# Differential attention: adding the scaled second map to the first by GpSimd and an accumulating transfer in SBUF

### What does this kernel compute?

```python
attn1 = jax.nn.softmax(jnp.einsum('bhqd,bhkd->bhqk', q1, k1) / scale, axis=-1)
attn2 = jax.nn.softmax(jnp.einsum('bhqd,bhkd->bhqk', q2, k2) / scale, axis=-1)
lam = lambda_param.reshape(1, NUM_HEADS, 1, 1)
out = jnp.einsum('bhqk,bhkd->bhqd', attn1 - lam * attn2, v)
```

### What was edited?

The second map is no longer transposed. GpSimd multiplies all of it by the coefficient, with `tensor_scalar` in two pieces (the last three quarters, then the first). It adds the first quarter to the first map itself, and issues a transfer from SBUF to SBUF that adds the other three quarters (128 x 1536 f32) to the first map. VectorE no longer scales or adds; it copies the first transposed quarter of every tile (before: of three in four), and its reciprocals are split and moved. TensorE transposes the first map alone; quarter 0 waits for GpSimd's addition, quarter 1 for the transfer. One `meet` group is moved to after turn 1.

```diff
-DVE_READS = [(t, 0) for t in (0, 2, 3)]
-DVE_JOINS = [0, 1, 3]
+DVE_READS = [(t, 0) for t in range(TPB)]
+SENT = S // 4
...
             def turn(i, t, n):
-                added = n == 1 or n == 0 and t in DVE_JOINS
...
+                if n == 0:
+                    pe.wait_ge(joined, i * 4 + t + 1)
+                elif n == 1:
+                    pe.wait_ge(summed[t], i * 16 + 16)
...
                 for c in range(4):
                     at = (4 * n + c) * P
-                    last = pe.matmul(p_t[n % 2][:, c, :], p[t][0][:, at:at + P], ident[:, :], start=True, stop=added,
-                                     is_transpose=True)
-                    if not added:
-                        last = pe.matmul(p_t[n % 2][:, c, :], p[t][1][:, at:at + P], ident[:, :], start=False, stop=True,
-                                         is_transpose=True)
+                    last = pe.transpose(p_t[n % 2][:, c, :], p[t][0][:, at:at + P], ident[:, :])
...
             def step(i, t):
...
-                if t % 2 == 0 and met:
-                    meet(met[0], met[1] // 2, 2)
                 if old:
                     turn(*old, 0)
...
                 if t % 2 == 0 and met:
+                    meet(met[0], met[1] // 2, 2)
                     meet(met[0], met[1] // 2, 3)
...
             def exp(i, t, m):
                 act.wait_ge(lifted, (i * 4 + t) * 4 + 2 * m + 2)
+                if m == 0 and t % 2 == 0 and (not isinstance(i, int) or i):
+                    act.wait_ge(kept, i * 2 - 2 + t // 2 + 1)
+                    act.wait_ge(coefs, i * 8 - 8 + 2 * t + 4)
...
-                if last and last[1] in DVE_JOINS:
-                    dve.wait_ge(coefs, (last[0] * 4 + last[1]) * 3 + 2)
-                    p1, p2 = (p[last[1]][m][:, 0:S // 4] for m in range(2))
-                    dve.scalar_tensor_tensor(p1, p2, coef[:, 0:1], p1, ALU.mult, ALU.add).then_inc(joined, 1)
...
             def scale(i, h, t):
...
-                g1, g23 = slice(S // 4, HALF), slice(HALF, S)
-                g = slice(S // 4 if t in DVE_JOINS else 0, HALF)
-                pool.tensor_tensor(p[t][1][:, g], p[t][1][:, g], coef[:, 0:1].broadcast_to([P, g.stop - g.start]), ALU.mult).then_inc(coefs, 1)
-                pool.wait_ge(coefs, 3 * n + 3)
-                pool.tensor_tensor(p[t][0][:, g1], p[t][0][:, g1], p[t][1][:, g1], ALU.add).then_inc(scaled, 1)
-                pool.tensor_tensor(p[t][1][:, g23], p[t][1][:, g23], coef[:, 0:1].broadcast_to([P, HALF]), ALU.mult).then_inc(scaled, 1)
+                pool.tensor_tensor(coef[:, t:t + 1], coef1[:, :], recip[:, t:t + 1], ALU.mult).then_inc(coefs, 1)
+                pool.wait_ge(coefs, 2 * n + 2)
+                stand(pool, passed)
+                pool.tensor_scalar(p[t][1][:, SENT:S], p[t][1][:, SENT:S], coef[:, t:t + 1], 1.0, ALU.mult, ALU.mult).then_inc(scaled, 1)
+                pool.tensor_scalar(p[t][1][:, 0:SENT], p[t][1][:, 0:SENT], coef[:, t:t + 1], 1.0, ALU.mult, ALU.mult).then_inc(scaled, 1)
+                pool.wait_ge(scaled, 2 * n + 1)
+                stand(pool, passed)
+                pool.dma_start(p[t][0][:, SENT:S], p[t][1][:, SENT:S], accum_op=ALU.add).then_inc(summed[t], 16)
+                pool.wait_ge(scaled, 2 * n + 2)
+                pool.tensor_tensor(p[t][0][:, 0:SENT], p[t][0][:, 0:SENT], p[t][1][:, 0:SENT], ALU.add).then_inc(joined, 1)
```

More of the change, by code:

```diff
@@ L523, in attend @@
         sums = sb("sums", [P, TPB, 2])
-        recip = sb("recip", [P, TPB, 2])
+        recip = sb("recip", [P, TPB])
         coef1 = sb("coef1", [P, 1])
-        coef = sb("coef", [P, 1])
+        coef = sb("coef", [P, TPB])
         keep = sb("keep", [P, 2, 2])
@@ L536, in attend @@
         q_in = [sem(f"q_in{t}") for t in range(TPB)]
-        scores, lifted, expd, recipd, coefs, scaled = map(sem, ("scores", "lifted", "expd", "recipd", "coefs", "scaled"))
-        joined = sem("joined")
+        scores, lifted, expd, coefs, scaled, joined = map(sem, ("scores", "lifted", "expd", "coefs", "scaled", "joined"))
+        recipd = sem("recipd")
+        summed = [sem(f"summed{t}") for t in range(TPB)]
         turned, read_dve, read_act, av_done, o_read, folded, o_ready, kept = map(
@@ L751, in step @@
             def step(i, t):
-                here, last, old, met, left = (tile_of(i, t, b) for b in (0, 1, TURN, MEET, LEAVE))
+                here, last, old, left = (tile_of(i, t, b) for b in (0, 1, TURN, LEAVE))
                 if here:
@@ L760, in step @@
                     lift(i, t, 1)
[L761 to L766, removed]
                 if last:
-                    if t % 2 and met:
-                        dve.wait_ge(kept, met[0] * 2 + met[1] // 2 + 1)
                     dve.wait_ge(expd, (last[0] * 4 + last[1]) * 2 + 2)
-                    dve.reciprocal(recip[:, last[1], :], sums[:, last[1], :]).then_inc(recipd, 1)
+                    lt = last[1]
+                    dve.reciprocal(recip[:, lt:lt + 1], sums[:, lt, 1:2]).then_inc(recipd, 1)
                 if here:
                     lift(i, t, 2)
-                if last and last[1] in DVE_JOINS:
-                    dve.wait_ge(coefs, (last[0] * 4 + last[1]) * 3 + 2)
-                    p1, p2 = (p[last[1]][m][:, 0:S // 4] for m in range(2))
-                    dve.scalar_tensor_tensor(p1, p2, coef[:, 0:1], p1, ALU.mult, ALU.add).then_inc(joined, 1)
                 if t % 2 and left:
@@ L785, in step @@
                        .then_inc(o_ready, 1)
+                if t % 2 and old:
+                    j = old[1] // 2
+                    dve.wait_ge(expd, (old[0] * 4 + 2 * j + 1) * 2 + 2)
+                    if not isinstance(old[0], int) or old[0]:
+                        dve.wait_ge(o_ready, old[0] * 2 + j - 1)
+                    dve.reciprocal(keep[:, j, :], sums[:, 2 * j:2 * j + 2, 0]).then_inc(kept, 1)
                 if here:
@@ L814, in scale @@
                 pool.tensor_tensor(coef1[:, :], sums[:, t, 0:1], lamb[:, bass.ds(h, 1)], ALU.mult).then_inc(coefs, 1)
-                pool.wait_ge(coefs, 3 * n + 1)
+                pool.wait_ge(coefs, 2 * n + 1)
                 pool.wait_ge(recipd, n + 1)
-                pool.tensor_tensor(coef[:, :], coef1[:, :], recip[:, t, 1:2], ALU.mult).then_inc(coefs, 1)
-                pool.wait_ge(coefs, 3 * n + 2)
-                g1, g23 = slice(S // 4, HALF), slice(HALF, S)
-                g = slice(S // 4 if t in DVE_JOINS else 0, HALF)
-                pool.tensor_tensor(p[t][1][:, g], p[t][1][:, g], coef[:, 0:1].broadcast_to([P, g.stop - g.start]), ALU.mult).then_inc(coefs, 1)
-                pool.wait_ge(coefs, 3 * n + 3)
-                pool.tensor_tensor(p[t][0][:, g1], p[t][0][:, g1], p[t][1][:, g1], ALU.add).then_inc(scaled, 1)
-                pool.tensor_tensor(p[t][1][:, g23], p[t][1][:, g23], coef[:, 0:1].broadcast_to([P, HALF]), ALU.mult).then_inc(scaled, 1)
+                pool.tensor_tensor(coef[:, t:t + 1], coef1[:, :], recip[:, t:t + 1], ALU.mult).then_inc(coefs, 1)
[8 more added lines that the diff above has]
+                pool.tensor_tensor(p[t][0][:, 0:SENT], p[t][0][:, 0:SENT], p[t][1][:, 0:SENT], ALU.add).then_inc(joined, 1)
             with pool.Fori(0, B) as b:
```

### What did one profiled run look like?

How to read it: one execution, slowest core, us unless ns; L and a number is a source line. 1 busy time by engine, 2 the same in 40 slices (tenths; PEclk the granted TensorE clock), 3 DMA queues, 4 the chain that set the end, 5 groups by cost and what they waited for, 6 DMA issues and landing times. The chain is left out here.

```text
span 4975.7 us, 119871 instructions
## 1 busy us (share of the span) xinstructions
PE 4863.8 (98%) x36176; PEld 3726.3 (75%) x36176; DVE 3656.6 (73%) x7302; ACT 3397.9 (68%) x4858; POOL 2759.3 (55%) x2779
## 2 busy tenths in 40 slices
PE   8999799999999999999999999999998999999998
PEld 6888577777777777777777777777776999998766
DVE  4444699999999999999999999999995322321115
ACT  3333599999999999999999999999995211111111
POOL 3222477887778877788777777778772000000110
PEclk9999899999999999999999999999999999998999
DMA  8665221112111221122111211121113001004977
GB/s 282 201 204 195 79 60 43 45 42 59 42 45 42 55 46 45 43 47 55 44 43 43 59 42 45 43 60 43 44 42 96 34 30 38 34 30 142 281 219 279
DMA packets 418607, 412.81 MB, mean 83 GB/s; under 512 B 123123, under 2 KB 330995, under 8 KB 412416
## 3 DMA queue, kind: packets, MB, share of 16 engines
q1 hardware_dynamic: 381184, 365.72, 26.1%
q0 software_dynamic: 16256, 21.30, 1.7%
q10 hardware_dynamic: 21120, 25.17, 1.5%
HBM read 281.50 MB, written 160.71 MB: 89 GB/s over the span
## 5 line engine op out<-in xcount | busy, mean ns | idle before, releaser
L714 ACT ACTIVATE attend_p<-attend_p,attend_nmax 128x2048 f32<-128x2048 f32 x1024 | 2057.0, 2009 | 187.5 <-DVE attend_p L748 187.5
L644 PE MATMUL attend_p_t<-attend_ident,attend_p 128*128 128x128 f32 x8192 | 1654.2, 278 | 10.1 <-ACT attend_aT L708 2.7
L622 PE MATMUL attend_p_s<-attend_k,attend_q 128*128 (+1 forms) x4096 | 1461.6, 438 | 23.8 <-DMA attend_q<-qd 21.5
L644 PEld LDWEIGHTS attend_p_t<-attend_ident,attend_p 128*128 128x128 f32 x8192 | 1061.2, 140 | 491.1 <-ACT attend_aT L708 239.2
L748 DVE TENSOR_SCALAR_CACHE_REDUCE attend_p<-attend_p_s,attend_low 128x1024 f32<-128x1024 f32 x1024 | 1303.3, 1273 | 60.9 <-PE attend_p_s L622 60.5
L748 DVE TENSOR_SCALAR_CACHE_REDUCE attend_p<-attend_p_s 128x1024 f32<-128x1024 f32 x1024 | 1243.3, 1214 | 55.5 <-PE attend_p_s L622 55.5
L647 PE MATMUL attend_p_t<-attend_ident,attend_p 128*128 128x128 f32 x4608 | 1068.0, 272 | 0.0
L708 ACT ACTIVATE attend_aT<-attend_p_t 128x512 f32<-128x512 f32 x1664 | 940.8, 590 | 67.1 <-PE attend_p_t L647 65.5
L824 POOL TENSOR_TENSOR attend_p<-attend_p,attend_coef 128x1024 f32<-128x1024 f32 x512 | 969.6, 1894 | 0.0
L823 POOL TENSOR_TENSOR attend_p<-attend_p 128x512 f32<-128x512 f32 x512 | 783.8, 1531 | 40.0
L647 PEld LDWEIGHTS attend_p_t<-attend_ident,attend_p 128*128 128x128 f32 x4608 | 650.3, 141 | 47.9
(11 more groups left out here) (169 smaller groups left out, 6769.1 us busy)
## 6 DMA issues: line engine op xcount, KB each, us to landing
attend_k<-kd SPq DMA_DIRECT2D x128, 512.0 KB, 8.0
attend_q<-qd SPq DMA_DIRECT2D x2048, 32.0 KB, 2.2
qd<-project_both SPq DMA_DIRECT2D x64, 512.0 KB, 2.9
kd<-project_both SPq DMA_DIRECT2D x64, 512.0 KB, 2.8
experts_ewg<-in_wge SPq DMA_DIRECT2D x32, 704.0 KB, 6.1
experts_ewu<-in_wue SPq DMA_DIRECT2D x32, 704.0 KB, 7.3
shared_sxT<-xnt_d SPq DMA_DIRECT2D x16, 1024.0 KB, 4.9
experts_ewd<-in_wde SPq DMA_DIRECT2D x32, 512.0 KB, 3.9
```

The costliest lines, as they stand in the source:

```text
L622: last = pe.matmul(p_s[n % 2][:, c * 512:(c + 1) * 512], q[t][:, n // 2, :], k[:, bass.ds((i // BPB) % 2, 1), n // 2, at:at + 512].rearran ...
L644: last = pe.matmul(p_t[n % 2][:, c, :], p[t][0][:, at:at + P], ident[:, :], start=True, stop=added, is_transpose=True)
L714: act.activation(p[t][m][:, :], p[t][m][:, :], ACT.Exp, bias=nmax[:, t, m:m + 1], scale=-1.0, accum_out=sums[:, t, m:m + 1]).then_inc(expd, 1)
```

### How fast was the old version?

| | |
|---|---|
| median of three runs | 4977.76 us (4974.3 to 4978.8) |
| the profiled execution: its own time | 4977.32 us |
| the profiled execution: span | 4975.7 us |
| granted TensorE clock, mean | 0.989 of full speed |
| TensorE busy (matmuls) | 4863.8 us, 98% |
| VectorE busy | 3656.6 us, 73% |
| ScalarE busy | 3397.9 us, 68% |
| GpSimd busy | 2759.3 us, 55% |
| DMA, mean | 83 GB/s |

### What was expected?

TensorE was taken to set the pace, VectorE and ScalarE close behind: a tile falls from 6.28 to 5.85 us, 0.43 x 512 tiles = 220 us less, about 4760 us. Predicted 4775 us, between 4700 and 5090.

### What happened to the run time?

Run time went up by 0.91%.

The changed kernel takes 5023.35 us (5021.96 to 5027.56, 4 runs) against 4977.32 us of the kernel before beside it: a ratio of 1.0091, 95% interval 1.0079 to 1.0104. It is 46 us slower; 4775 us were forecast. The profiled execution took 5021.96 us, with a span of 5020.3 us.

The account below looks back on a forecast made before the run.

Parts of the forecast that it names:

- TensorE set the pace, 6.28 us a tile, and gives back 0.99 us: Middle of the attention: TensorE bounds a tile at 6.28 us; removing nine transposes saves 0.99 us, leaving about 5.3.
- VectorE and ScalarE stand close behind, at 5.6 and 5.7 us: Middle of the attention: after the change VectorE needs some 5.6 us a tile, ScalarE 5.7; with small gaps, 5.85.
- That sum: Whole attention: 0.43 us less in each of 512 tiles, 220 us in all, giving about 4760 us.
- GpSimd stays under 5.7 us: GpSimd per tile, 5.0 us before: loses multiplies, gains one transfer issue of about 1 us, stays under 5.7 us.
- it just fits: Each tile's adding transfer of 768 KB lands in 6 us by size; 7 us are left before the second quarter's turn.
- Its two numbers: For each tile's adding transfer: a landing of 6 us, and 7 us left of 13 after about 6 before issue.
- The way to the slower side: TensorE waits for the sum each tile: transfer needs 9 us or GpSimd's scale no quicker; 5350 us; chance of slower 0.37.
- Its milder case: The adding transfer needs 8 us and not 9, TensorE waiting in each tile: 5060 us.

### Why was the prediction wrong?

**The main cause of the outcome.** The changed kernel gained about 239 us in its tiles and lost 285 us at the changes of head. At each of them four loads bring the next head's keys, 2 MB at once. The accumulating transfers issued behind them landed in up to 15.4 us and not 6.0, TensorE stood for 6.7 to 8.6 us waiting for the sum, and came back at half its clock (0.54 granted in the 7 us after one such wait). With the keys loaded for two heads only, the changed kernel took 4738.8 us; with all keys loaded in eight pieces over eight tiles, 4744.3 us, 233 us less than the kernel before; as it is, 5023.4 us. The kernel before didn't gain from the same spreading (ratio 1.0003).

**TensorE set the pace, 6.28 us a tile, and gives back 0.99 us with the nine accumulated transposes: right.** In the changed kernel with its key loads spread over eight tiles, TensorE was busy 1,822 us of 2,000 in 344 tiles, 5.30 us a tile; the prediction said 5.3.

**VectorE and ScalarE stand close behind, at 5.6 and 5.7 us, so that a tile takes 5.85: right.** In the same run they were busy 1,951 and 1,938 us, 5.67 and 5.63 us a tile, and a tile took 5.81 us. The whole came to 4744 us, where the sum had given about 4760. That sum was the time of a kernel without the collision.

**GpSimd stays under 5.7 us: right.** In the changed kernel the issue of a transfer took 0.86 us (1 us was estimated), and the scale by a column of scalars 1.55 us for 1,536 elements a row and 0.69 us for 512, against 1.89 us for 1,024 by a broadcast multiply before. GpSimd was busy 4.74 us a tile with the loads spread. The Trainium skill, page "GPSIMD Engine Reference", section 4.1, puts operations with one input at roughly line rate and those with two inputs at about half the speed of VectorE; the trace agrees: on 512 elements a row GpSimd's scale took 687 ns, as long as VectorE's copy out of PSUM (686 ns), and its addition of two maps 1,577 ns, where VectorE's scale and addition in one took 867 ns in the kernel before.

**The transfer lands in about 6 us, and 7 us are left for it; "it just fits": this is the step that failed.** What failed is that one landing was taken for all of them. TensorE came for the sum 6.9 us after the issue of its transfer, and the usual landing was 6.0 us. So the slack was 0.9 us, and the key loads share the DMA engines: 2 MB once in 16 tiles, with 8.0 us to their own landing already on the page of the kernel before.

```profile
attend_k<-kd SPq DMA_DIRECT2D x128, 512.0 KB, 8.0
```

The prediction put nothing in for them, and at the changes of head the landing was up to 15.4 us. Priced from that row in hindsight, as an estimate, 32 heads with 8.0 - 0.9 = 7 us each are 227 us, and the sum would have come to about 4760 + 227 = 4990 us, close to the time before. The rest is the low clock after each stall. With the keys taken away at 31 changes of head, 9.2 us went for each; in the trace of the changed kernel one of the stalls is 7.3 us, and TensorE's steps from there to the start of its next tile, at a granted clock of 0.54, took 6.8 us, where the same steps took 5.0 two tiles before it. That makes 9.1 us.

**Its two numbers were near by luck.** The median landing was the 6.0 us of the forecast, but the forecast scaled it by size from a plain load, and a plain copy of the same 768 KB landed in 3.9 us; that the transfer adds brought the other 2.1. For the 6.9 us, 7 were forecast: 13 us from when the scale can begin, less 6 until the issue. In the trace TensorE was ready for the second quarter 10.3 us after the end of the exponentials (2051.54 to 2061.88), and the issue came after 3.4 of them. Both terms were 2.6 us or more too long, and the error fell out of the difference.

**The way to the slower side named the right wait with the wrong rhythm.** It let the transfer be late in every tile (7.0 us a tile, 5350 us). In the trace it was on time in most tiles, and late at each change of head. Its milder case was also added up wrongly: with a landing of 8 us the same formula gives (5 + 8) / 2 = 6.5 us a tile and 5090 us, where 5060 stands.

**What was not the cause.** That the transfer adds and doesn't copy about doubles its share of the DMA engines (61.8% against 32.5%), but with a plain copy in its place the longest wait still was 7.4 us and the time 4989.7 us in a single run, 34 us less. Nor was it the load on the DMA engines in the mean: 0.89 of them were busy in the run of 4744 us, 0.82 in that of 5023 us.

### What carries over to other kernels?

When work moves from an engine to a DMA in each step of a loop, its median landing isn't enough: look through the issues for the largest transfers that run beside it, even if they come once in sixteen steps, as here, and cost nothing before, and compare their time with the slack. If the slack is shorter, load ahead in small pieces, one per step, before judging the change. A wait list with few and long waits, at a period of the loop around, was the sign of such a collision here (20 waits of 6.7 to 8.6 us, 102 us apart).

### What did the runs show of the hardware?

- An accumulating transfer within SBUF of 768 KB landed in 6.0 us, and a copy of the same shape in 3.9; by the queue's share, 0.618 x 2000 / 314 = 3.9 us of all 16 DMA engines against 0.325 x 2000 / 316 = 2.1. Its issue held GpSimd for 0.86 us against 0.59.
- A transfer of GpSimd's queue behind 2 MB of another queue was nearly shut out, not slowed by half: 0.02 MB in 7 us, against 0.79 MB in 6 us ahead of them. The same 2 MB in eight loads with rows of 8 KB, and not four with rows of 16 KB, left it 0.37 MB in 7 us and cut the longest landing from 15.4 to 13.2 us; the eight also took 5.8 us to issue and not 2.0, and which of the two helped is open.
- The same DMA engines, busy to 0.89, served transfers of 6.1 us in the median and 8.1 at most, when the keys were issued beside them in single loads of 256 KB. Four loads of 512 KB, one in a tile, left landings of up to 11.7 us.
- TensorE, 7.3 us without a matmul, was granted 0.54 of its full clock in the next 7 us and 1.00 in the 7 us after those.
